# Two-layer hypergraph network, f32 in high and low parts: the hidden tile turned by VectorE and transfers

### Which function is being tuned?

```python
def hypergraph_conv(x, adj, W, b):          # x: [32,256,Din], adj: [32,256,256]
    H = (adj != 0).astype(x.dtype)
    w = adj.reshape(N, -1)[:, :C]           # first row of adj
    xw = jnp.einsum('ncd,hd->nch', x, W)
    Dn = jnp.einsum('nce,ne->nc', H, w);  Dn = jnp.where(Dn > 0, 1.0 / Dn, 0.0)
    Be = H.sum(axis=1);                   Be = jnp.where(Be > 0, 1.0 / Be, 0.0)
    m = Be[:, :, None] * jnp.einsum('nce,nch->neh', H, xw)
    return Dn[:, :, None] * jnp.einsum('nce,neh->nch', H, m) + b

h = jax.nn.relu(hypergraph_conv(x, adj, W1, b1))    # 256 -> 512
h = layer_norm(h, gamma, beta)
y = hypergraph_conv(h, adj, W2, b2) + x             # 512 -> 256
out = _layernorm(x + y)
```

### What does the change do?

The hidden tile is no longer turned by TensorE. ScalarE writes relu(pre) to `hid`, VectorE transposes it in 32x32 blocks, and four transfers within SBUF for each graph, one for each group of 32 source partitions, spread the blocks so that features lie on partitions. `cut_t` reads this from SBUF through a rearranged view; its low part stays on VectorE except for tile (0, 0), on GpSimd. W2 comes turned by the host, in the matching order of features; gamma and beta come as one small tensor of a value per partition and feature group, the gain is weighed on ScalarE, its mean over features comes from a product with a constant, and beta's part likewise. b1 and b2 are spread over partitions by one-row products into z's banks. W1's low parts go from GpSimd to VectorE, the low parts of the last y also. y, o and their second tiles have a bank each (the second ones in s's banks), a_ps has two buffers, semaphores are kept for each b, and the order on every engine is new. The output of graph 3's first tile is stored from ScalarE's queue. `be` is no longer cut in two; the low part of H B^-1 is one pass from `be`.

```diff
+        blocks_turned = sb("blocks_turned", [P, RING, QB, B, P])
+        turned = sb("turned", [P, RING, QB, B, HB, Q])
-        a_ps = ps("a_ps", [P, B, C])
+        a_ps = ps("a_ps", [P, RING, B, C])
-        t_ps = ps("t_ps", [P, HB, P])
-        y_ps = ps("y_ps", [P, B, D])
-        o_ps = ps("o_ps", [P, B, D])
+        y_ps = ps("y_ps", [P, DH])
+        o_ps = ps("o_ps", [P, DH])
+        y_of = (y_ps[:, 0:D], s_ps[:, 0, 0:D])
+        o_of = (o_ps[:, 0:D], s_ps[:, 1, 0:D])
...
+            def turn(n):
+                for b in range(B):
+                    sp.wait_ge(blocks_made[b], n + 1)
+                    if n >= RING:
+                        sp.wait_ge(tlo_made[b], n - RING + 1)
+                for i in range(QB):
+                    sp.dma_start(turned[:, n % RING, i], blocks_turned[i * Q:(i + 1) * Q, n % RING]).then_inc(turn_landed[n], 16)
...
-            sp.dma_start(b1_all[:], b1_b2[0:DH].partition_broadcast(P)).then_inc(b1_loaded, 16)
             load_adj(2)
             load_x(2)
-            sp.dma_start(w2_in[:], w2).then_inc(w2_loaded, 16)
-            sp.dma_start(gamma_all[:], gamma.partition_broadcast(P)).then_inc(gamma_loaded, 16)
+            sp.dma_start(w2t_in[:], w2t).then_inc(w2_loaded, 16)
             load_adj(3)
             load_x(3)
-            sp.dma_start(beta_all[:], beta.partition_broadcast(P)).then_inc(beta_loaded, 16)
-            sp.dma_start(b2_all[:], b1_b2[DH:DH + D].partition_broadcast(P)).then_inc(b2_loaded, 16)
+            turn(0)
+            turn(1)
+            turn(2)
+            turn(3)
+            store(0)
+            store(1)
+            store_last(1)
+            store(2)
...
+            def cut_t(n, b):            # ScalarE
+                act.wait_ge(turn_landed[n], 16 * QB)
+                if n >= RING:
+                    act.wait_ge(y_done[b], n - RING + 1)
+                act.activation(by_quarter(t_hi[:, n % RING, b]), by_feature(n, b), ACT.Copy).then_inc(thi_made[b], 1)
...
+            def turn_blocks(n, b):      # VectorE
+                dve.wait_ge(relu_made[b], n + 1)
+                if n >= RING:
+                    dve.wait_ge(turn_landed[n - RING], 16 * QB)
+                dve.transpose(in_blocks(n, b), hid[:, n % RING, b]).then_inc(blocks_made[b], 1)
+            def cut_t(n, b):            # VectorE
+                dve.wait_ge(thi_made[b], n + 1)
+                dve.tensor_tensor(by_quarter(t_lo[:, n % RING, b]), by_feature(n, b),
+                                  by_quarter(read(t_hi[:, n % RING, b])), ALU.subtract).then_inc(tlo_made[b], 1)
+            def cut_last_y(b):
+                dve.wait_ge(yhi_made[b], N)
+                dve.tensor_tensor(y_lo[:, N - 1, b], y_all[:, (N - 1) % RING, b], read(y_hi[:, N - 1, b]),
+                                  ALU.subtract).then_inc(last_ylo_made[b], 1)
...
-            def turn_hidden(n, b):      # TensorE
-                for h in range(HB):
-                    mm = pe.transpose(t_ps[:, h], pre[:, n % RING, b, h * P:(h + 1) * P], ident[:])
-                mm.then_inc(t_turned, 1)
+            def average_g():
+                pe.wait_ge(gain_summed, 1)
+                pe.matmul(gain_mean_ps, averager[:], gain_sum[:], start=True, stop=True).then_inc(gain_averaged, 1)
+                pe.wait_ge(beta_summed, HB)
+                pe.matmul(beta_w2_ps, ones[:], beta_sum[:, HB - 1], start=True, stop=True).then_inc(beta_spread, 1)
```

More of the change, by code:

```diff
@@ L25, in hypergraph_kernel @@
     ROOT = DH ** -0.5
-    assert C == B * P and D == B * P and (N, B) == (4, 2)
+    SQUARED = {(0, 1), (1, 1), (2, 1), (3, 1)}
+    assert C == B * P and D == B * P and (N, B) == (4, 2) and HB == QB
     ctx = ExitStack()
@@ L37, in sem, with pair @@
             return ctx.enter_context(nc.semaphore(name))
-        ident = sb("ident", [P, P])
+        def pair(name):
+            return [sem(f"{name}{b}") for b in range(B)]
         ones = sb("ones", [P, P])
+        averager = sb("averager", [P, P])
         minus_half = sb("minus_half", [P, B])
@@ L61, in hypergraph_kernel @@
         skip = sb("skip", [P, N, B, D])
+        res = skip
         HT = sb("HT", [P, N, B, C], f32r)
@@ L129, in hypergraph_kernel @@
         glo_made = sem("glo_made")
[L130 to L135, removed]
+        ht_made = pair("ht_made")
         be_made = sem("be_made")
[L137 to L140, removed]
+        htbhi_made = pair("htbhi_made")
@@ L185, in read, with squared_so_far, bn_so_far, in_blocks @@
             return cut.bitcast(f32)
[L187 to L196, removed]
+        def squared_so_far(n):
+            return sum((m, 1) in SQUARED for m in range(n + 1))
+        def bn_so_far(n, b):
+            return sum((m, b) not in SQUARED for m in range(n + 1))
+        def in_blocks(n, b):
+            return blocks_turned[:, n % RING, :, b]
+        def by_feature(n, b):
+            return turned[:, n % RING, :, b].rearrange("p i h q -> p h i q")
+        def by_quarter(cut):
+            return cut.rearrange("p h (i q) -> p h i q", i=QB)
         block = ctx.enter_context(nc.Block())
@@ L209, in load_w1, with store, store_last @@
                 sp.dma_start(w1t_in[:, b], w1t[:, b]).then_inc(w1_loaded[b], 16)
+            def turn(n):
[5 more added lines that the diff above has]
+                    sp.dma_start(turned[:, n % RING, i], blocks_turned[i * Q:(i + 1) * Q, n % RING]).then_inc(turn_landed[n], 16)
+            def store(n):
+                for b in range(B):
+                    sp.wait_ge(fin_made[b], n + 1)
+                sp.dma_start(out[n], res[:, n]).then_inc(stored, 16)
+            def store_last(b):
+                sp.wait_ge(last_fin_made[b], 1)
+                sp.dma_start(out[N - 1, :, b], res[:, N - 1, b]).then_inc(stored, 16)
             sp.dma_start(adj_in[:, 0, 0], adj_t[0, :, 0]).then_inc(first_adj_loaded[0], 16)
@@ L412, in _, with store_last @@
+            def store_last(b):
+                act.wait_ge(last_fin_made[b], 1)
+                act.dma_start(out[N - 1, :, b], res[:, N - 1, b]).then_inc(stored, 16)
             act.dma_start(adj_in[:, 0, 1], adj_t[0, :, 1]).then_inc(first_adj_loaded[1], 16)
-            cut_row0(0, 0)
-            cut_row0(0, 1)
+            act.dma_start(biases[:], b1_b2).then_inc(biases_loaded, 16)
+            act.dma_start(affine[:], gamma_beta).then_inc(affine_loaded, 16)
+            cut_row0(0)
+            keep_b2()
@@ new lines, in _ @@
+            weigh_gain(3)
+            relu(0, 1)
+            cut_a(1)
+            cut_s(2, 1)
+            cut_s(2, 0)
+            relu(0, 0)
+            scale_edges(3, 1)
+            hidden_mean(0)
+            scale_edges(3, 0)
+            hidden_squares(0)
+            cut_a(2)
+            cut_s(3, 0)
+            cut_s(3, 1)
+            keep_beta()
+            cut_g(1)
+            relu(1, 1)
+            cut_t(0, 1)
+            cut_g(0)
+            cut_t(0, 0)
+            hidden_mean(1)
@@ L459, in _ @@
+            relu(1, 0)
+            hidden_squares(1)
+            relu(2, 0)
+            relu(2, 1)
+            hidden_mean(2)
+            cut_a(3)
+            hidden_squares(2)
+            cut_t(1, 1)
+            cut_t(1, 0)
+            cut_y(0, 1)
+            cut_y(0, 0)
+            relu(3, 1)
+            relu(3, 0)
+            hidden_mean(3)
             cut_t(2, 0)
-            relu(2, 1)
+            hidden_squares(3)
+            cut_t(2, 1)
+            cut_y(1, 1)
             cut_y(1, 0)
-            cut_y(1, 1)
@@ L522, in clamp_degrees, with cut_s @@
+            def cut_s(n, b):
+                dve.wait_ge(shi_made[b], n + 1)
+                dve.tensor_tensor(S_lo[:, n, b], s_ps[:, b, 0:C], read(S_hi[:, n, b]), ALU.subtract).then_inc(slo_made[b], 1)
             def clamp_degrees(n):
-                dve.wait_ge(sums_kept, n + 1)
-                dve.tensor_scalar(degree_safe[:, n], degree[:, n], TINY, None, ALU.max).then_inc(degsafe_made, 1)
+                for b in range(B):
+                    dve.wait_ge(shi_made[b], n + 1)
+                dve.tensor_scalar(degree_safe[:, n], s_ps[:, :, C], TINY, None, ALU.max).then_inc(degsafe_made, 1)
@@ L642, in _, with centre_gain @@
+            def centre_gain(k):
+                part = slice(2 * k, 2 * k + 2)
+                dve.wait_ge(gain_averaged, 1)
+                dve.tensor_tensor(gain[:, part], gain[:, part], gain_mean_ps.unsqueeze(1).broadcast_to([P, 2, D]),
+                                  ALU.add).then_inc(centred, 1)
             make_h(0, 0)
@@ L669, in _ @@
-            keep_sums(1)
-            cut_factor_lo(2)
+            cut_a(0)
+            weigh_beta(0)
+            cut_edges(2, 1)
+            cut_edges(2, 0)
+            weigh_beta(1)
+            cut_s(1, 1)
+            cut_s(1, 0)
+            make_h(3, 0)
+            weigh_beta(2)
+            scale_z(0, 1)
             clamp_degrees(1)
-            scale_edges_lo(2, 0)
-            cut_s(1)
-            scale_edges_lo(2, 1)
```

(142 more changed lines are left out.)

749 lines of the change are left out of this document (317 added, 432 removed).

### What did one profiled run look like?

One profiled execution on the slowest core, in us unless ns is written; L12 is line 12 of the kernel. 1 busy time (PEld: TensorE's weight loads), 2 busy tenths in 40 slices (PEclk: granted clock), 3 DMA queues, 4 the chain that ended last, 5 costly groups with the idle time before them and its releaser, 6 DMA issues.

```text
span 62.7 us, 1131 instructions; the slowest of 8 cores (60.0 to 62.7 us)
## 1 busy us (share of the span) xinstructions
PE 50.3 (80%) x340; PEld 45.7 (73%) x340; DVE 46.7 (75%) x145; ACT 33.9 (54%) x78; POOL 27.6 (44%) x43
## 2 busy tenths in 40 slices
PE   3999688699269999999999999999999999460000
PEld 3997576688067788999898999979999997450000
DVE  0089699232999999999969999498995986959500
ACT  2550267830825798847991890277780948260600
POOL 5118009960090010080972596029449694807400
PEclk9999999999999999999999999999999999999555
DMA  0895994799991000000000000000000000404062
GB/s 0 212 209 61 206 312 111 133 308 284 370 350 41 0 10 0 0 0 0 0 0 0 0 16 0 0 0 0 0 0 0 0 10 0 167 0 167 5 240 94
DMA packets 3030, 5.19 MB, mean 83 GB/s; under 512 B 336, under 2 KB 976, under 8 KB 3024
## 3 DMA queue, kind: packets, MB, share of 16 engines
q1 hardware_dynamic: 2880, 4.98, 29.3%
q10 hardware_dynamic: 144, 0.13, 0.6%
HBM read 4.06 MB, written 1.05 MB: 82 GB/s over the span
## 4 chain that ended last, share of the span: by engine, by line
PE 56%; DMA 18%; DVE 8%; SPq 5%; issue 4%; POOL 2%; POOLq 1%; DVEq 0%
DMA adj_in<-adj_t 18%; PE y_ps L781 16%; PE z_ps L781 14%; PE o_ps L781 8%; PE t_ps L842 6%; PE a_ps L781 5%; PE s_ps L781 5%; DVE res L584 2%; SPq L209 1%; SPq L206 1%; DVE HT L487 1%; POOLq L29 1%; DVE pre L549 1%; POOL rstd_o L271 1%; DVE S_lo L515 1%
## 5 line engine op out<-in xcount | busy, mean ns | idle before, releaser
L266 POOL TENSOR_TENSOR y_lo<-y_all,y_hi 128x256 fp32r<-128x256 f32 x8 | 5.8, 739 | 5.4 <-ACT y_hi L396 5.4
L392 ACT ACTIVATE t_hi<-t_ps 128x512 fp32r<-128x512 f32 x8 | 4.8, 597 | 5.6 <-PE t_ps L842 5.6
L487 DVE TENSOR_SCALAR_CACHE_REDUCE HT<-adj_in 128x256 fp32r<-128x256 f32 x8 | 3.0, 415 | 6.3 <-DMA adj_in<-adj_t 6.3
L252 POOL TENSOR_TENSOR skip<-x_in,b_all 128x512 f32<-128x512 f32 x4 | 5.2, 1291 | 3.5 <-ACT b_all L348 3.5
L787 PE MATMUL o_ps<-ones 128*128 128x128 f32 x26 | 5.4, 382 | 1.0 <-POOL ones L278 1.0
L238 POOL TENSOR_TENSOR x_lo<-x_in,x_hi 128x512 fp32r<-128x512 f32 x4 | 5.1, 1287 | 2.3 <-ACT x_hi L344 2.3
L549 DVE SCALAR_TENSOR_TENSOR pre<-z_ps,dn,b_all 128x512 f32<-128x512 f32 x8 | 5.8, 741 | 0.1
L787 PEld LDWEIGHTS o_ps<-ones 128*128 128x128 f32 x26 | 5.0, 287 | 1.0 <-POOL ones L278 1.0
L400 ACT ACTIVATE res<-res,shift_o,rstd_o 128x256 f32<-128x256 f32 x6 | 3.3, 593 | 4.4 <-DVE shift_o L606 4.4
L567 DVE SCALAR_TENSOR_TENSOR t_lo<-t_ps,t_hi 128x512 fp32r<-128x512 f32 x8 | 5.5, 682 | 0.2
L257 POOL TENSOR_TENSOR HTb_lo<-adj_in,HTb_hi 128x2 fp32r<-128x2 f32 x4 | 0.8, 210 | 10.3 <-ACT HTb_hi L329 8.1
(11 more groups left out here) (104 smaller groups left out, 147.1 us busy)
## 6 DMA issues: line engine op xcount, KB each, us to landing
x_in<-x SPq DMA_DIRECT2D x4, 256.0 KB, 9.1
adj_in<-adj_t SPq DMA_DIRECT2D x3, 256.0 KB, 11.3
out<-res SPq DMA_DIRECT2D x3, 256.0 KB, 2.2
w1t_in<-w1t SPq DMA_DIRECT2D x2, 256.0 KB, 7.0
w_in<-w SPq DMA_DIRECT2D x1, 512.0 KB, 12.1
b_all<-b_b SPq DMA_DIRECT2D x1, 256.0 KB, 9.9
gamma_all<-gamma SPq DMA_DIRECT2D x1, 256.0 KB, 11.8
beta_all<-beta SPq DMA_DIRECT2D x1, 256.0 KB, 10.5
```

Of the source, the lines that this page charges most:

```text
L252: pool.tensor_tensor(skip[:, n], x_in[:, n], b2_all[:].unsqueeze(1).broadcast_to([P, B, D]), ALU.add).then_inc(skip_made, 1)
L266: pool.tensor_tensor(y_lo[:, n, b], y_all[:, n % RING, b], read(y_hi[:, n, b]), ALU.subtract).then_inc(ylo_made, 1)
L392: act.activation(t_hi[:, n % RING, b], t_ps[:], ACT.Relu).then_inc(thi_made, 1)
L487: dve.tensor_scalar(HT[:, n, e], adj_in[:, n, e], 0.0, FEW, ALU.not_equal, ALU.add, accum_out=counts[:, n, e:e + 1]).then_inc(ht_made, 1)
```

### What were the times without the change?

| what | value |
|---|---|
| time, three runs | 63.03 us (62.91 to 63.09) |
| span of the profiled execution, slowest core | 62.7 us (cores 60.0 to 62.7) |
| TensorE matmul busy | 50.3 us (80%) |
| TensorE weight load busy | 45.7 us (73%) |
| VectorE busy | 46.7 us (75%) |
| ScalarE busy | 33.9 us (54%) |
| GpSimd busy | 27.6 us (44%) |
| chain that ended last: PE, DMA, DVE | 56%, 18%, 8% of the span |

### What was expected?

The prediction took TensorE to set the pace from 20 to 53 us, VectorE a close second. From 63.0 us it took 2.2 for that stage and 0.5 for the start, giving 60.3 us, range 58.4 to 62.7.

### Faster or slower?

New time over old: 1.095, so slower.

The changed kernel takes 68.90 us (68.56 to 69.42) against 63.06 us; the ratio is 1.095, with a 95% interval of 1.089 to 1.101. It is 5.8 us slower, and the range of the prediction, 58.4 to 62.7 us, does not hold it.

The account below looks back on a forecast made before the run.

Parts of the forecast that it names:

- TensorE loses 3.7 us of work net: TensorE, 20 to 53 us: transposes of 4.6 us go, two products estimated at 0.4 us each come; net 3.7 us less.
- VectorE gains 1.8 us net: VectorE: new turns (5.4 us), low parts, centring and beta's passes, less the passes taken off; net about 1.8 us more.
- The stage shrinks by 2 to 2.5 us: Stage from 20 to 53 us: VectorE comes to roughly 31 us, so only 2 to 2.5 of TensorE's 3.7 us are won.
- The start gains 0.5 us: Ahead of 20 us: b1 broadcast no longer precedes loads of graphs 2 and 3, TensorE skips the first-turn stop; 0.5 us won.
- The transfers as the way to the other side, 64.3 us: Each turn costs a VectorE pass plus 2.2 us landing; four TensorE gaps over 1 us give 64.3 us; slower: chance 0.13.
- The tail keeps its steps: Behind 53 us: the chain from res to store, 7 us after the last product, stays; the second store's own queue gives little.

### Why was the prediction wrong?

**The main cause.** The changed kernel needs 68.9 us instead of 63.1 because VectorE, and what hangs on it, became what TensorE waits for. VectorE is busy 52.4 us instead of 46.7, and its order makes TensorE, which was busy 32.9 of the 33 us from 20 to 53 us before, wait twice for long on the slowest core: 2.4 us up to 20.95 us for the low part of S, and 2.1 us up to 37.3 us for the low part of the gain. Behind each wait the granted clock falls, so that it averages 0.91 from 20 to 57 us where it was 1.00. How the 5.8 us divide is shown only in part.

**The late gain.** The mean of the gain, its centring on VectorE at 30.0 and 31.3 us, the cuts on ScalarE and 3.0 us of low parts on GpSimd end at 37.3 us, 2.1 us after TensorE has nothing else to do, and this on all eight cores. The 4.7 us behind the wait run at a mean granted clock of 0.64. With only this chain put earlier the kernel took 66.2 us, 2.7 us less. Of these, 0.7 us show on the median core (64.4 to 63.7 us) and 1.3 us on the longest core without the other wait (65.3 to 64.0). The rest most likely goes with the other wait, which the trace of that kernel has on no core although nothing ahead of it was changed.

**The wait for the low part of S** comes for the most part from GpSimd's passes beside VectorE, which stretch VectorE's. In the changed kernel one core of eight had it in the trace, with 66.4 us against 64.1 to 65.3; the others came to that place later, most of them at a granted clock of 0.57 to 0.61 from 10 to 20 us. With the old start put back (the biases spread by transfers instead of one-row products, so that TensorE came sooner), all eight cores had it and the time stayed at 68.75 us. With the old start and the earlier gain chain together the kernel took 67.35 us at best (median 68.4). With three skips of GpSimd also moved out of the stretch in which VectorE makes the low parts for graphs 1 and 2, it took 65.5 us (65.26 to 66.06), the two low parts of H B^-1 took 0.87 us instead of 1.90, and the wait fell from 2.3 to 0.4 us. Against the earlier gain chain alone these later edits win nothing that can be told: the ratios to the kernel before beside them are 1.041 and 1.044.

**What is left,** that ratio of 1.041 or some 2.6 us, is not isolated. 0.3 us lies outside the spans (the time exceeds the longest span by 2.1 to 2.2 us instead of 1.8 to 1.9). For the rest VectorE, busy 35.6 of the 37 us from 20 to 57 us in that best kernel, is the likely holder, argued from its load. A move speaks for it: 2.4 us of beta's passes put into that stage made the kernel 2.4 us longer, though they also stood right ahead of a pass that TensorE waits for. No run took the eight turns out.

Point by point:

- *TensorE loses 3.7 us of work net.* The count agrees by luck, 298 instructions instead of 340: the 42 transposes went, and eight new instructions were made up for by eight warm-up products fewer. The sum itself gives 3.8 (4.6 less 0.8), and it left out the one-row products of the biases, 1.2 and 1.9 us at the start. In time TensorE was busy 53.5 instead of 50.3 us, because its products ran slower for long stretches.
- *VectorE gains 1.8 us net.* This is the step that failed first: VectorE gained 5.7 us (46.7 to 52.4). The turns were priced right (5.5 us measured, 5.4 estimated). What was mis-sized were passes that read SBUF while GpSimd works: `dn` (two elements a partition) 2.8 us where it had been 0.6, HTb_lo, which now reads a second tensor, 6.1 instead of 4.8, beta's four passes 3.3 us instead of the estimated 1.6. The estimate also took both low parts of W1 for VectorE, though only one moved; that error points the other way.
- *The stage shrinks by 2 to 2.5 us, since VectorE then has as much as TensorE.* It did not shrink: TensorE's last product ended at 60.7 us instead of 55.9. Two totals that fit side by side were taken for a schedule that fits. The sum holds no term for when the gain or the low part of S is ready, nor for the clock behind such a wait; the chain was read only for its passes' lengths.
- *The start gains 0.5 us.* Up to the first gather it lost 1.4 us in the median of the cores and 2.4 us between the two slowest ones, behind the one-row products that the sum had left out. But putting the old start back alone gave 68.75 us, nothing won: VectorE's queue up to 21 us held TensorE for 2.3 us at S_lo, and the clock fell behind that wait. What is lost at the start and what is lost behind it do not simply add up.
- *The transfers as the way to the other side, 64.3 us* (TensorE idle at each graph for a turn to land). The side was right and the reason wrong. Without the transfers the kernel took 68.8 us in the median and 67.3 us at best, and core for core the spans were those of the changed kernel (64.0 to 65.1 against 63.8 to 65.6 us, leaving out the cores that waited at S_lo), so their landing time is hidden. The gaps came from the gain and from VectorE, there were two and not four, and the lower clock behind them was not in the sum.
- *The tail keeps its steps.* It did, and was even shorter: 5.7 us after the end of TensorE's last product against 6.8.

### What carries over to other kernels?

When work moves from the busiest engine to the second, add up the second engine with its passes as long as they are beside a busy GpSimd, and then look at when each thing is ready: one late constant (here the low part of the gain) costs its wait and then the slower clock behind it. Before an edit is given a number, compare all cores and not only the slowest: here the slowest core had a wait of its own, and an edit that did not touch it seemed to win its time as well. Price a one-row product on TensorE by its columns, not by its row. In a full schedule, one edit's gain may be taken by the next wait, so try edits together before judging any of them, and take care that an in-order queue is not made to wait for the moved piece.

### What did the runs show of the hardware?

A VectorE instruction on two elements a partition can take as long as GpSimd's pass beside it. The instruction that makes `dn`, in the kernel before and in the changed one (duration min, median, max in ns, start of first and last):

```profile
L532 DVE SCALAR_TENSOR_TENSOR dn<-degree,degree_inv x4: 141/150/153, 9.5 to 38.2; 128x2 f32<-128x2 f32 x4
```

```profile
L593 DVE SCALAR_TENSOR_TENSOR dn<-degree_safe,degree_inv x4: 148/726/1159, 11.9 to 37.9; 128x2 f32<-128x2 f32 x4
```

The longest, 1.16 us, ran beside the two GpSimd passes of the gain's low part (1.5 us each), and passes whose one large input is in PSUM kept their time (`pre` 0.74 us in both). A pass that reads a single tensor in SBUF was stretched as well: beta's first, 0.89 us beside GpSimd in the changed kernel and 0.31 us with GpSimd idle in a kernel where it was moved behind the first turn. The Trainium skill, page "GPSIMD Engine Reference", section "Specifications", says that GpSimd shares its SBUF interfaces with VectorE and that they contend where a VectorE instruction is in a 2-port perf mode or has two SBUF inputs. The traces agree for two SBUF inputs, with the sizes above; whether beta's first pass is in such a mode no run shows.

A wait of TensorE can cost more than its own length, through the clock. Behind the wait of 2.1 us for the gain the record has 0.5 and 1.0 only, mean 0.64 over 4.7 us, which is an estimated 1.7 us of full speed lost (4.7 times 0.36) on top of the wait. The Trainium skill, page "TensorE: Matmul & The Clock Gate", Part 1, says that the half rate is the resting state and that activity releases the full one; the stretches behind these waits agree.

The record of the granted clock is not always to be trusted at the start. On the core shown it says 1.00 from 0 to 20 us, but a pair of 256-column products took 0.63 us at 11.35 us and 0.40 us at 18.1 us:

```profile
17.85 0.41 PE L844 MATMUL a_ps<-S_hi,x_hi 128*128 128x256 f32 x2
18.10 0.40 PE L844 MATMUL a_ps<-S_hi,x_lo 128*128 128x256 f32 x2
```

By the durations the first pair ran at 1.2 GHz, and six of the other cores do have 0.57 to 0.61 in their records from 10 to 20 us. So products of one shape, compared over time, are the better clock.

ScalarE's function table (1.28 us) was loaded at 1.2 us in the kernel before, while the first transfer was under way, and at 3.5 us after it had landed in the changed one, where two waits stand ahead of the first activation. With that activation cut into two, one wait each, it was loaded at 2.2 us; a kernel with the same order at its start but the uncut activation had it at 4.1 us.
